# Loading an expert table into registers once per turn instead of word by word

### What does this kernel compute?

```python
x = x + xattn(layernorm(x), ctx, ...)            # x: 4 x 1024 x 256
# _L0_ffn_ref on layernorm(x): T = 4096 tokens, E = 32 experts
scores = softmax(xf @ Wg)
weights, indices = top_k(scores, 4)
for e in range(E):
    tok, w = tokens of expert e, their weights   # up to C = 4 * P // E
    y = y.at[tok].add((silu(xf[tok] @ W1[e]) * (xf[tok] @ W3[e]) @ W2[e]) * w[:, None])
z = silu(xf @ Ws1) * (xf @ Ws3) @ Ws2
x = x + y + z
```

### Which lines change?

Before, each engine had two registers for the table: a word was loaded when the first block that needs it came up, and the word that a turn shares with the one before stayed in its register. After, a turn begins with one load of all its words, the shared one included, into as many registers (11 on TensorE, 5 on ScalarE). The last, short turn loads one word. The shift and mask that take a block's byte out of its word are as before.

```diff
         def packed_table(eng, name, row, n):
-            assert n // PACK % 2 == 0
-            regs = [eng.alloc_register(f"{name}{k}") for k in range(2)]
+            words = 1 + n // PACK
+            regs = [eng.alloc_register(f"{name}{k}") for k in range(words)]
 
             def load_turn(i):
-                values = {0: eng.snap(regs[0], min_val=0, max_val=2 ** 31 - 1)} if not isinstance(i, int) or i else {}
+                used = words if not isinstance(i, int) or i < BLOCKS // n else 1
+                eng.reg_load(regs[:used], tabp[row:row + 1, bass.ds(i * (n // PACK), used)])
+                values = [eng.snap(r, min_val=0, max_val=2 ** 31 - 1) for r in regs[:used]]
 
                 def of_block(q):
                     w, byte = (q + PACK) // PACK, (q + PACK) % PACK
-                    if w not in values:
-                        eng.reg_load([regs[w % 2]], tabp[row:row + 1, bass.ds(i * (n // PACK) + w, 1)])
-                        values[w] = eng.snap(regs[w % 2], min_val=0, max_val=2 ** 31 - 1)
+                    if w >= used:
+                        return None
                     return ((values[w] >> (8 * byte)) & (E - 1)).with_bounds(min_val=0, max_val=E - 1)
                 return of_block
             return load_turn
```

### Where does the old version spend its time?

How to read it: one execution, slowest core, us unless ns; L and a number is a source line. 1 busy time by engine, 2 the same in 40 slices (tenths; PEclk the granted TensorE clock), 3 DMA queues, 4 the chain that set the end, 5 groups by cost and what they waited for, 6 DMA issues and landing times.

```text
span 868.0 us, 17306 instructions
## 1 busy us (share of the span) xinstructions
PE 768.5 (89%) x3710; PEld 579.8 (67%) x3711; DVE 520.2 (60%) x1496; ACT 447.7 (52%) x1834; POOL 376.8 (43%) x352
## 2 busy tenths in 40 slices
PE   7776999999899898989876789999999999999870
PEld 5564677767677776767754448787778888886440
DVE  1773226676959494959575625555555555553678
ACT  2455777676676766676713004454555555553000
POOL 1001332338383746556585424555555655654000
PEclk9988999999999999999996999999999999999895
DMA  6345322235353435499449786666665555554996
GB/s 245 98 136 159 115 86 85 95 108 188 95 189 125 168 123 179 138 290 369 160 136 372 255 277 219 212 212 197 204 205 179 182 178 181 180 183 140 349 354 208
DMA packets 132866, 164.31 MB, mean 189 GB/s; under 512 B 11253, under 2 KB 120771, under 8 KB 132803
## 3 DMA queue, kind: packets, MB, share of 16 engines
q1 hardware_dynamic: 118979, 121.66, 44.5%
q0 software_dynamic: 13824, 41.96, 13.3%
HBM read 84.77 MB, written 78.81 MB: 188 GB/s over the span
## 4 chain that ended last, share of the span: by engine, by line
PE 56%; DVE 22%; DMA 8%; ACT 6%; issue 5%; SPq 2%; DVEq 1%; ACTq 0%; POOLq 0%
PE psum L1481 13%; PE psum L1256 10%; PE psum L1336 9%; PE psum L1378 8%; PE psum L1493 7%; PE psum L1420 4%; DMA xblk<-expert_lists 4%; DVE big L1234 3%; ACT sm L788 3%; PE psum L1431 3%; DVE ln1g L946 3%; DMA big<-in_x 2%; DVE x L983 2%; PE psum L1399 2%; PE psum L1279 1%
## 5 line engine op out<-in xcount | busy, mean ns | idle before, releaser
L679 POOL DMA_INDIRECT y_d<-sm,yrow x160 | 154.8, 968 | 135.8 <-issue 89.5
L1481 PE MATMUL psum<-big,xbT 128*128 x640 | 167.1, 384 | 0.6 <-DVE xbT L1206 0.4
L788 ACT ACTIVATE sm<-psum,nmax 128x77 f32<-128x77 f32 x512 | 157.3, 366 | 15.4 <-DVE nmax L1096 15.4
L1378 PE MATMUL psum<-big,pT 128*128 (+1 forms) x640 | 149.3, 390 | 2.1 <-DVE res L1111 2.1
L665 POOL DMA_INDIRECT expert_lists<-rows,slot x128 | 125.9, 983 | 51.0 <-issue 38.5
L1336 PE MATMUL psum<-big,xnT 128*128 (+2 forms) x384 | 140.3, 515 | 3.6 <-ACT sm L788 3.0
L646 POOL TENSOR_TENSOR sm<-sm,sinv 128x1232 f32<-128x1232 f32 x32 | 72.1, 2252 | 160.4 <-DVE sinv L1120 160.1
L1378 PEld LDWEIGHTS psum<-big,pT 128*128 128x128 f32 x640 | 123.3, 197 | 18.7 <-DVE res L1111 2.2
L788 ACT ACTIVATION_READ_ACCUMULATOR sm<-psum,nmax 128x1 f32 x512 | 127.3, 249 | 0.0
L1481 PEld LDWEIGHTS psum<-big,xbT 128*128 128x128 f32 x640 | 109.7, 191 | 12.3 <-issue 3.7
L1336 PEld LDWEIGHTS psum<-big,xnT 128*128 128x128 f32 x384 | 70.8, 191 | 60.8 <-issue 52.2
(11 more groups left out here) (183 smaller groups left out, 1026.9 us busy)
## 6 DMA issues: line engine op xcount, KB each, us to landing
xblk<-expert_lists SPq DMA_DIRECT2D x160, 160.0 KB, 2.3
y_d<-zero SPq DMA_DIRECT2D x32, 512.0 KB, 4.0
big<-y_d SPq DMA_DIRECT2D x32, 512.0 KB, 8.7
big<-in_L_ffn_W SPq DMA_DIRECT2D x16, 320.0 KB, 7.9
expert_lists<-filler SPq DMA_DIRECT2D x32, 160.0 KB, 2.7
xin<-in_x SPq DMA_DIRECT2D x36, 128.0 KB, 2.1
big<-in_x SPq DMA_DIRECT2D x8, 512.0 KB, 3.5
xres<-in_x SPq DMA_DIRECT2D x8, 512.0 KB, 5.2
```

The lines of the kernel that those rows point to most:

```text
L679: pool.indirect_dma_start(out=y_d, out_offset=bass.IndirectOffsetOnAxis(ap=yrow[:, q:q + 1], axis=0), in_=eo[:, q, :], in_offset=None).the ...
L788: last = nc.scalar.activation(sm[:, t % 2, h * SK:(h + 1) * SK], head_scores(h, h + 1), ACT.Exp, bias=nmax[:, t % 2, h:h + 1], accum_out=s ...
L1378: last = mm(o_ps[:, 0:D], pT[:, to % 2, c, :], VO[:, bass.ds(batch(jo, po), 1), c, :], start=c == 0, stop=c == CK - 1)
L1481: last = mm(bank(2 + q % 2)[:, 0:2 * H], xbT[:, q % 2, k, :], ew[:, bass.ds(e, 1), k * 2 * H:(k + 1) * 2 * H], start=k == 0, stop=k == KC - 1)
```

### What were the times without the change?

| what | before |
|---|---|
| time of the profiled execution | 870.08 us |
| its span | 868.0 us |
| PE / PEld busy | 768.5 us (89%) / 579.8 us (67%) |
| DVE / ACT / POOL busy | 520.2 (60%) / 447.7 (52%) / 376.8 us (43%) |
| expert stage, first to last matmul with W1 and W3 (L1481) | 519.9 to 788.8 us |
| loads of a table word (L361) | 40 on PE's queue, 40 on ACT's |

### What was predicted before the run?

TensorE's own work was taken to set the expert stage's pace. Long loads adding up to 1.05 us at three later turns and 0.35 us before the first block, less absorbed waits, gave +0.7 us: 870.8 us, range 869.0 to 873.0.

### Faster or slower?

New time over old: 1.0118, so slower.

The changed kernel takes 881.17 us (median of 6 runs, 878.1 to 888.27) beside 870.12 us for the kernel before (6 runs, 867.55 to 871.8): 1.2% slower, ratio 1.0118 with a 95% interval of 1.0081 to 1.0155. Of all 17 executions of the changed kernel on record (876.93 to 888.27 us) the median is 878.35 us, so the six drew rather high; all 17 lie above 871.8 us, the highest of the kernel before. The profiled execution took 876.93 us, the fastest of the 17, so the trace shows about 7 us of the 11.

A forecast was written before the change was run, and what follows sets the result against it.

The forecast's parts named there:

- the price of the long load: TensorE's eleven-word load at each turn's start: some 0.65 us, about 35 ns a word, 0.35 us more than the load before.
- the loads that the change removes had cost nothing: Expert stage: 36 one-word TensorE loads, about 11 us of queue, are hidden behind the matmuls and off the path.
- the turn's start is where the long load shows: Lead is short at turn starts: the addition can show in full at three later turns, 1.05 us; 0.35 us before the first block.
- the way to the slower side: Eleven-word load at 1.19 us plus register moves, all four turns without lead: about 1 us more each, near 874 us; slower 0.18.
- the waits for gathered rows absorb some: First half of the expert stage: these waits absorb the shift at the turn of block 40; no separate size given.
- ScalarE doesn't matter here: Expert stage: ScalarE has slack, busy little more than half the time; removing 30 of its 40 loads of 280 ns gains nothing.

### Why was the prediction wrong: the price of the long load?

The forecast was 870.8 us, no change; the kernel took 881.17 us, beside 870.12 us before. **The main cause is that TensorE's sequencer stands for 1.6 to 3.7 us in each of its four eleven-word register loads, where 0.65 us was forecast, and that little of this is hidden at a turn's start.** TensorE's idle time put down to its own issue ahead of a block's first transpose went from 2.2 us to 10.8 us. With TensorE's loads changed alone the ratio was 1.0106, beside 1.0118 for the full change.

The durations fit a price of about 0.24 us for each access to the table. The two that begin off a 16-byte boundary (words 10 and 30) go word by word and took 3.13 and 2.65 us. The two that begin on one (words 0 and 20) by this reading still end in three single words: 1.58 us at word 20, and 3.72 us for the first load of the stage, whose further 2.1 us no run explains. The waits ahead of the four turns grew by 2.7, 2.5, 1.2 and 2.3 us, so the boundary accounts for a part alone. With the table respaced so that every load was aligned and twelve words wide, the kernel took 876.33 us (ratio 1.0055); with that same table moved by 8 bytes, 888.66 us (1.0209).

- **Right: the loads that the change removes had cost nothing.** 36 loads of 304 ns left TensorE's queue, and no engine's work or pace shows it. All in all TensorE's loads took 13.9 us before and 11.4 us after; the long ones stand where little hides them. Away from the turns the blocks were 1.63 us apart, before with a load or without, and after.
- **Right: the turn's start is where the long load shows.** At block 120 it began 0.9 us before the matmuls ran out; of its 2.65 us and the 0.5 us of register moves after it 2.26 us were bare.
- **Wrong, and the step that failed: the price of the long load, "about 35 ns for each word".** It came from one row, SyncE's eight words in 528 ns beside one word in about 280 to 304 ns, read as a price by the word. Those eight words always start at a multiple of eight, so by the same reading they are two accesses of four words, and 528 ns is 0.28 us and one more access of 0.24 us. TensorE's words start at 0, 10, 20 and 30. Predicted was 0.65 us; measured were 3.72, 3.13, 1.58 and 2.65 us. Off a boundary the price of a word is 0.24 us, seven times what I took: 8 words took 1.95 to 2.27 us off one and 0.60 us on one, 5 words 1.44 us and 0.60 us.
- **Too small as well: the way to the slower side.** It took the slowest single load before, 1.19 us, for all four turns and came to 874 us. What made that row long was not asked; even the aligned table's first load took 3.2 us.
- **Missing from the sum: the clock.** The granted clock, at its full 2.4 GHz before the gap at 726 us, read 0.74 and 0.84 in the two 4 us stretches after 2.26 us without a matmul. Full clock is 1.00 and the lower level of 1.2 GHz is 0.50. Busy time times the missing clock is 3.26 x 0.26 + 4.00 x 0.16 = 1.5 us. The kernel before had 1.00 throughout that part. That the gap brings the fall about isn't shown: in the same trace the clock stayed at 1.00 after the gaps of 2.47 and 1.20 us, and with TensorE's loads changed alone it stayed there after the same gap of 2.26 us.
- **Right in kind: the waits for gathered rows absorb some.** TensorE waited 1.8 us for them, beside 4.3 us before; with TensorE's loads changed alone it was 3.4 us.
- **Right, for the reason that its loads are short: ScalarE doesn't matter here.** Its five words always start at a multiple of four and took 540 ns. A kernel with eleven words at once on ScalarE alone took 880.62 us, but its loop was also made 40 blocks long in place of 16, and ScalarE stood for 2.7 and 2.4 us at the loop's two jumps back, beside 0.27 us before; the one 2.57 us load without such a jump cost TensorE 0.53 us.

The sum of the trace: 10.8 - 2.2 = 8.6 us of issue, less 2.5 us of waits for rows, 1.5 us of clock around block 120 and 0.7 us more missing clock at the stage's start than before (2.0 beside 1.3 us between 516 and 528 us) make 8.3 us. From the end of the work before the stage to the last of its matmuls with W1 and W3 the kernel took 279.9 us (516.63 to 796.5) beside 271.8 us (517.04 to 788.8), 8.1 us more.

The median of the six runs lies 4 us above that profiled execution, and much of the spread goes with the clock: of the 17 executions the fastest took 876.93 us at a mean granted clock of 0.956, the slowest 888.27 us at 0.946. The missing share of the span is 38.5 us (0.044 x 875.2) and 47.9 us (0.054 x 886.5), 9.4 us more for an execution that took 11.3 us longer. That the loads set off the lower clock is not shown; in the kernel with the aligned table one fall followed a wait of 1.7 us for gathered rows at 622 us, far from any load. The loss is there at an equal clock too: at 0.954, ten executions of the kernel before took 868.37 to 873.24 us and five of the changed kernel 877.26 to 878.15 us.

The Trainium skill, in "Runtime: NRT & Kernel Launch", section "Instruction fetch mechanics", gives a TENSOR_LOAD about 200 ns for each register even in bulk, for the loads that the runtime puts in; the ones here are the kernel's own and read SBUF. The traces come near that figure for loads that begin off a 16-byte boundary (2647 ns for 11 words, 2871 to 3421 ns for 12), and not for those on one (868 ns for 12 words, 597 ns for 8), where the measurement decides.

What stays open: the aligned table still costs 5.5 us. Its profiled execution was the slowest of its ten (879.11 us, the fastest 868.88), with a span 9.0 us longer than before. It gives 3.6 us more issue wait (5.8 beside 2.2 us), mostly from the first load of the stage, 1.1 us more of waits for rows (5.4 beside 4.3 us) and a slower clock (0.951 beside 0.956), and it began the stage 2.0 us later (519.08 beside 517.04 us). Nor do the durations follow 0.24 us an access to the end: five single words would take 1.3 us and took 1.44 us, and loads of one kernel with the same width and alignment differ by up to 0.55 us (2.87 and 3.42 us). Why TensorE's first load costs more in every kernel (1.19 us for one word beside 0.30 later, 1.97 for two beside 0.54, 3.20 for twelve aligned beside 0.87) was not tried. DMA traffic is heavy there, but ScalarE's first eleven aligned words took 1.43 us, little more than its later 1.29 us.

### What carries over to other kernels?

A register load is not one price: count its accesses from its start address and width, at every turn of the loop, since a stride of 10 words is aligned in one turn of two. A wide load saves much queue time only if it begins on 16 bytes (11 words off a boundary took 2.65 us and more, eleven single loads would take 3.3 us), and even then many short loads that hide behind a busy engine are better than one at the point where the sequencer has the least lead. Lengthening a loop's body is a change of its own: here it cost ScalarE 2.4 to 2.7 us at each jump back. A row from another engine or tile is a price only after its address pattern is compared too.

### What did the runs show of the hardware?

- A register load from SBUF took 0.28 to 0.31 us for one word, 0.54 us for two and 0.78 us for three, about 0.24 us for each further access. The longer loads fit four words to one access when the load begins on a 16-byte boundary (12 words in 0.85 to 1.10 us), and single words for the rest and for everything off a boundary (12 words in 2.87 to 3.42 us, 8 bytes off one). Three words took 0.78 us even from words 8 and 28 of the table, on a boundary. The accesses themselves are inferred from the durations.
- TensorE and ScalarE show the same pattern: eleven words took 2647 ns and 2733 ns from word 30, and 1581 ns and 1293 ns from word 20.
- TensorE's first register load of the stage took longer than its later ones: one word 1.19 beside 0.30 us, twelve aligned words 3.20 beside 0.87 us.
- ScalarE's loop of 40 blocks stood for 2.7 and 2.4 us at its two jumps back, its loop of 16 blocks for 0.27 us, and the instruction queue moved 55 packets in place of 42.
- 8 bytes of table placement were worth 12.3 us of 876 us.
